# Expert-sorted tokens: gather by an inverse permutation and scatter back to token rows

### What is the reference?

```python
x = x + L0(_gn(x))        # convolutions and attention
x = x + L1(_gn(x))        # nearest of 1024 codes
x = x + L2(_gn(x))        # the layer that the change touches
x = x + L3(_gn(x))        # chained convolutions
...
# L2: xf is (4096, 256)
h = jax.nn.relu(xf @ router_w1.T + router_b1)
router_logits = h @ router_w2.T + router_b2
router_probs = jax.nn.softmax(router_logits, axis=-1)
route_prob_max = jnp.max(router_probs, axis=-1)
routes = jnp.argmax(router_probs, axis=-1)
qkv = _moe_linear(xf, routes, qkv_w, qkv_b)          # xf @ w[route].T + b[route]
...                                                  # rope, attention in 8 x 8 windows, 8 heads
of = _moe_linear(out.reshape(-1, C), routes, proj_w, proj_b)
of = of * route_prob_max[:, None]
```

### What was edited?

The route stage now stores the tokens in their own order with plain transfers, and computes the inverse permutation: for each row of the sorted order the token that belongs there (`token`) and the row to which its result goes (`row`; rows without a token get a spare row behind the 4096). For this VectorE builds one-hot matrices of the place within a slot and of the slot, and TensorE multiplies them over the 32 tiles of tokens. The first linear stage gathers its input by `token`, the projection scatters its output by `row`, and combining loads plain rows. Most transposes come behind the logits in program order, the router's second bias is added by VectorE instead of by a product, and the weights of the first linear stage load in the codebook stage. The window stage is unchanged.

```diff
             sp.dma_start(E2[:, :, :], codes.rearrange("(c p) k -> p c k", p=P)).then_inc(e_in, 16)
+            load_weights(sp)
             sp.wait_ge(zeros_set, 1)
             per = zeros.shape[1]
             count = 0
-            for rows in (Xs, Os):
+            for rows in (Os,):
                 flat = rows.rearrange("(p r) c -> p (r c)", p=P)
...
-        b2 = sb("rb2", [1, EXPERTS], F32)
+        b2 = sb("rb2", [P, EXPERTS], F32)
...
+        inrow = sb("inrow", [P, PAIRS, P], F16)
+        inslot = sb("inslot", [P, PAIRS, SLOTS], F16)
+        ids = sb("ids", [P, PAIRS, 2, SLOTS], F16)
...
+        ROW_PARTS = 4
+        EARLY = 4
+        SPLIT = 9
...
-            load_weights(sp)
-
-        @block.gpsimd
-        def _(pool):
-            pool.wait_ge(xt_ready, PAIRS // 2)
-            pool.wait_ge(pos_ready, 1)
-            for i in range(PAIRS):
-                nc.gpsimd.indirect_dma_start(out=Xs, out_offset=bass.IndirectOffsetOnAxis(ap=pos[:, i:i + 1], axis=0),
-                                             in_=XT[:, i, :], in_offset=None).then_inc(scattered, 16)
-            pool.wait_ge(scattered, 16 * PAIRS)
+            for r in range(PAIRS // 2):
+                sp.wait_ge(xt_ready, r + 1)
+                sp.dma_start(Xt[2 * r * P:2 * (r + 1) * P, :].rearrange("(j p) c -> p j c", p=P), XT[:, 2 * r:2 * r + 2, :]).then_inc(x_stored, 16)
+            sp.wait_ge(x_stored, 16 * PAIRS // 2)
...
-                transposed(2 * t)
-                transposed(2 * t + 1)
+                if t < EARLY:
+                    transposed(t)
+            for r in range(EARLY, EARLY + 2):
+                transposed(r)
...
+            def transposed(r):
+
+                if r >= 3:
+                    pe.wait_ge(xt_ready, r - 2)
+                for q in range(4):
+                    i, c = 2 * r + q // 2, q % 2
+                    last = nc.tensor.transpose(psx[:, r % 3, q * P:(q + 1) * P], xw[:, c, i * P:(i + 1) * P], ident)
+                last.then_inc(xt_done, 1)
+
             hidden(0)
             for t in range(TILES):
                 if t + 1 < TILES:
                     hidden(t + 1)
-                for r in (2 * t, 2 * t + 1):
-                    if r >= 3:
-                        pe.wait_ge(xt_ready, r - 2)
-                    for q in range(4):
-                        i, c = 2 * r + q // 2, q % 2
-                        last = nc.tensor.transpose(psx[:, r % 3, q * P:(q + 1) * P], xw[:, c, i * P:(i + 1) * P], ident)
-                    last.then_inc(xt_done, 1)
+                if t < EARLY:
+                    transposed(t)
                 pe.wait_ge(relu_done, t + 1)
                 for q in range(NT // P):
                     i = t * (NT // P) + q
                     o = psl[:, i * EXPERTS:(i + 1) * EXPERTS]
-                    nc.tensor.matmul(o, hid[:, t % 2, q * P:(q + 1) * P], w2[:, :], start=True, stop=False)
-                    last = nc.tensor.matmul(o, cst[0:1, 1, :], b2[0:1, :], start=False, stop=True)
+                    last = nc.tensor.matmul(o, hid[:, t % 2, q * P:(q + 1) * P], w2[:, :], start=True, stop=True)
                 last.then_inc(logits_done, 1)
+            for r in range(EARLY, SPLIT):
+                transposed(r)
 
             pe.wait_ge(onehot_ready, 1)
             half = PAIRS * EXPERTS
@@ -1763,6 +1780,16 @@
             for k in range(2):
                 last = nc.tensor.matmul(psc[:, k * half:(k + 1) * half], cst[:, k, :], rhs, start=True, stop=True)
             last.then_inc(count_done, 1)
+            for r in range(SPLIT, PAIRS // 2):
+                transposed(r)
+
+            pe.wait_ge(ids_ready, 2)
+            for i in range(PAIRS):
+                if i % (PAIRS // ROW_PARTS) == 0:
+                    pe.wait_ge(rows_ready, i // (PAIRS // ROW_PARTS) + 1)
+                last = nc.tensor.matmul(ps[:, 0:2 * SLOTS], inrow[:, i, :], ids[:, i, :, :].rearrange("p k j -> p (k j)"),
+                                        start=(i == 0), stop=(i == PAIRS - 1))
+            last.then_inc(found, 1)
...
+            dve.wait_ge(w_in, 16 * LOADS)
+            logits = te[3][:, :, :]
+            step(V.tensor_tensor(logits, psl[:, 0:PAIRS * EXPERTS].rearrange("p (i e) -> p i e", e=EXPERTS),
+                                 b2[:, :].unsqueeze(1).to_broadcast([P, PAIRS, EXPERTS]), ALU.add))
             step(V.tensor_reduce(out=tk[0][:, :], in_=logits, axis=AX_X, op=ALU.max))
...
-            V.tensor_copy(pos[:, :], tk[3][:, :]).then_inc(pos_ready, 1)
+            step(V.tensor_copy(pos[:, :], tk[3][:, :]))
+            step(V.tensor_copy(posi[:, 0, :], tk[3][:, :]))
+            step(V.tensor_scalar(out=posi[:, 1, :], in0=posi[:, 0, :], scalar1=P.bit_length() - 1, scalar2=None, op0=ALU.arith_shift_right))
+            step(V.tensor_copy(place[:, 1, :], posi[:, 1, :]))
+            step(V.scalar_tensor_tensor(out=place[:, 0, :], in0=place[:, 1, :], scalar=-float(P), in1=tk[3][:, :], op0=ALU.mult, op1=ALU.add))
+
+            step(V.tensor_tensor(inslot[:, :, :], count[:, 0:SLOTS].unsqueeze(1).to_broadcast([P, PAIRS, SLOTS]),
+                                 place[:, 1, :].unsqueeze(2).to_broadcast([P, PAIRS, SLOTS]), ALU.is_equal))
+            V.tensor_tensor(ids[:, :, 0, :], inslot[:, :, :], count[:, 0:PAIRS].unsqueeze(2).to_broadcast([P, PAIRS, SLOTS]),
+                            ALU.mult).then_inc(ids_ready, 1)
+            V.tensor_scalar(out=ids[:, :, 1, :], in0=inslot[:, :, :], scalar1=count[:, P:P + 1], scalar2=None, op0=ALU.mult).then_inc(ids_ready, 1)
+            for k in range(ROW_PARTS):
+                n = PAIRS // ROW_PARTS
+                part = slice(k * n, (k + 1) * n)
+                V.tensor_tensor(inrow[:, part, :], count[:, 0:P].unsqueeze(1).to_broadcast([P, n, P]),
+                                place[:, 0, part].unsqueeze(2).to_broadcast([P, n, P]), ALU.is_equal).then_inc(rows_ready, 1)
 
             step(V.tensor_tensor(tcmp[:, :, :], tilec[:, :, :], ex[1][:, :].unsqueeze(1).to_broadcast([P, SLOTS, EXPERTS]), ALU.is_ge))
             step(V.tensor_reduce(out=tsum[:, :], in_=tcmp[:, :, :], axis=AX_X, op=ALU.add))
             step(V.tensor_copy(expert[:, :], tsum[:, :]))
-
-
-def layer2_sorted_linear(nc, sem, tag, src, dst, weights, expert, ident):
+            step(V.tensor_scalar(out=spare[:, 1, :], in0=count[:, 0:SLOTS], scalar1=float(P), scalar2=count[:, P:P + 1], op0=ALU.mult, op1=ALU.add))
+            step(V.tensor_scalar(out=spare[:, 0, :], in0=spare[:, 1, :], scalar1=float(N), scalar2=None, op0=ALU.add))
+            dve.wait_ge(found, 1)
+            step(V.tensor_copy(idf[:, 0, :], ps[:, 0:SLOTS]))
+            step(V.scalar_tensor_tensor(out=idf[:, 1, :], in0=idf[:, 0, :], scalar=float(P), in1=ps[:, SLOTS:2 * SLOTS], op0=ALU.mult, op1=ALU.add))
+            step(V.tensor_scalar(out=idf[:, 2, :], in0=idf[:, 1, :], scalar1=-1.0, scalar2=0.0, op0=ALU.add, op1=ALU.max))
+            step(V.tensor_copy(token[:, :], idf[:, 2, :]))
+            step(V.scalar_tensor_tensor(out=spare[:, 1, :], in0=idf[:, 1, :], scalar=0.0, in1=spare[:, 0, :], op0=ALU.is_equal, op1=ALU.mult))
+            step(V.scalar_tensor_tensor(out=spare[:, 2, :], in0=idf[:, 1, :], scalar=-1.0, in1=spare[:, 1, :], op0=ALU.add, op1=ALU.add))
+            step(V.tensor_copy(row[:, :], spare[:, 2, :]))
...
+def layer2_sorted_linear(nc, sem, tag, src, dst, weights, expert, ident, token=None, row=None):
             def store(b, j):
+                if row is not None:
+                    return
                 sp.wait_ge(y_ready, j + 1)
                 sp.dma_start(dst[ds(j * P, P), :], y[:, b, :]).then_inc(stored[b], 16)
 
-            for b in range(XB):
-                load(b, b * P)
+            if token is None:
+                for b in range(XB):
+                    load(b, b * P)
             with sp.Fori(0, ROUNDS - 1) as r:
                 for b in range(XB):
-                    sp.wait_ge(t_done, r * XB + (b + 1))
-                    load(b, r * (XB * P) + (XB + b) * P)
+                    if token is None:
+                        sp.wait_ge(t_done, r * XB + (b + 1))
+                        load(b, r * (XB * P) + (XB + b) * P)
                     store(b, r * XB + b)
             for b in range(XB):
                 store(b, SLOTS - XB + b)
             for b in range(XB):
                 sp.wait_ge(stored[b], 16 * ROUNDS)
+
+        @block.gpsimd
+        def _(pool):
+            for j in range(SLOTS if row is not None else 0):
+                pool.wait_ge(y_ready, j + 1)
+                nc.gpsimd.indirect_dma_start(out=dst, out_offset=bass.IndirectOffsetOnAxis(ap=row[:, j:j + 1], axis=0),
+                                             in_=y[:, j % XB, :], in_offset=None).then_inc(stored[j % XB], 16)
+            for j in range(SLOTS if token is not None else 0):
+                if j >= XB:
+                    pool.wait_ge(t_done, j - XB + 1)
```

(89 more changed lines are left out.)

### What does the profiler show before the change?

How to read it: one execution, slowest core, us unless ns; L and a number is a source line. 1 busy time by engine, 2 the same in 40 slices (tenths; PEclk the granted TensorE clock), 3 DMA queues, 4 the chain that set the end, 5 groups by cost and what they waited for, 6 DMA issues and landing times. The chain is left out here.

```text
span 2516.9 us, 54857 instructions
## 1 busy us (share of the span) xinstructions
PE 2264.3 (90%) x20690; PEld 1039.8 (41%) x20691; DVE 1947.6 (77%) x2268; ACT 1418.3 (56%) x1887; POOL 282.0 (11%) x282
## 2 busy tenths in 40 slices
PE   4979999998899999999999999979973797977899
PEld 1434344443343333333333333334542466864333
DVE  5989799797899999999999999977941235834412
ACT  6242332320699999999999999923210114833522
POOL 4000000000000000000000000004513103614000
PEclk9989999999999999999999999989975898986899
DMA  5010012200700000000000000033141455443101
GB/s 217 1 27 26 17 38 55 53 1 1 156 10 11 10 11 10 11 10 11 10 11 10 11 10 11 10 137 138 33 170 49 154 179 187 143 133 119 31 1 67
DMA packets 92812, 144.18 MB, mean 57 GB/s; under 512 B 35859, under 2 KB 69651, under 8 KB 89491
## 3 DMA queue, kind: packets, MB, share of 16 engines
q1 hardware_dynamic: 83858, 111.34, 13.9%
q0 software_dynamic: 8704, 29.37, 3.7%
HBM read 88.25 MB, written 52.43 MB: 56 GB/s over the span
## 5 line engine op out<-in xcount | busy, mean ns | idle before, releaser
L1201 ACT ACTIVATE prob<-S 128x1024 f32<-128x1024 f32 x1024 | 950.6, 1070 | 60.1 <-PE S L1236 48.6
L1340 DVE TENSOR_TENSOR acc<-acc,prob 128x1024 f32<-128x1024 f32 x800 | 928.3, 1240 | 0.6 <-ACT prob L1201 0.6
L1236 PE MATMUL S<-Qst,Kst 128*32 128x512 f16 x8216 | 540.3, 380 | 22.4 <-ACT prob L1201 14.6
L1262 PE MATMUL PO<-prob,V 128*32 128x512 f32 x4096 | 531.0, 593 | 9.2 <-DVE X L1309 9.2
L1236 PEld LDWEIGHTS S<-Qst,Kst 128*32 128x32 f16 x8216 | 215.7, 97 | 469.0 <-issue 220.7
L435 PE MATMUL PT<-xflat,wreg 128*128 128x512 f16 x1440 | 316.8, 382 | 0.0
L847 DVE SCALAR_TENSOR_TENSOR X<-qpad,wd,X 128x1024 f32<-128x1024 f32 (+2 forms) x192 | 231.9, 1280 | 9.1 <-ACT X L542 8.6
L389 PE MATMUL PT<-xflat,wreg 128*128 128x512 f16 x960 | 219.9, 390 | 14.4 <-DVE wreg L788 8.2
L435 PEld LDWEIGHTS PT<-xflat,wreg 128*128 128x128 f16 x1440 | 140.3, 97 | 179.3 <-issue 7.8
L1262 PEld LDWEIGHTS PO<-prob,V 128*32 128x32 f32 x4096 | 126.3, 110 | 112.9 <-DVE X L1309 13.1
L389 PEld LDWEIGHTS PT<-xflat,wreg 128*128 128x128 f16 x960 | 93.0, 97 | 141.2 <-issue 14.2
(11 more groups left out here) (304 smaller groups left out, 2461.8 us busy)
## 6 DMA issues: line engine op xcount, KB each, us to landing
qkv_by_expert<-qkvy SPq DMA_DIRECT2D x40, 384.0 KB, 2.5
Qst<-q_parts SPq DMA_DIRECT2D x68, 128.0 KB, 2.9
Kst<-k_parts SPq DMA_DIRECT2D x32, 256.0 KB, 10.7
wreg<-L_conv_W_dram SPq DMA_DIRECT2D x2, 3200.0 KB
qkvw<-qkv_w_dram SPq DMA_DIRECT2D x2, 3072.0 KB, 14.5
tokens_by_expert<-zeros SPq DMA_DIRECT2D x5, 1024.0 KB
attended_by_expert<-zeros SPq DMA_DIRECT2D x5, 1024.0 KB
qkvxs<-tokens_by_expert SPq DMA_DIRECT2D x40, 128.0 KB, 2.2
```

The costliest lines, as they stand in the source:

```text
L1201: nc.scalar.activation(prob[:, k % PRING, :, :], S[:, k % RING, :, :], ACT.Exp, scale=SPLIT2).then_inc(exp_done, 1)
L1236: last = nc.tensor.matmul(S[r:r + HD, k % RING, hh, :], Kst[:, g * HG + h, m * P + r:m * P + r + HD], Qst[:, g, h, :], start=True, stop=True)
L1262: last = nc.tensor.matmul(PO[h * HD:(h + 1) * HD, :], V[:, m, (g * HG + h) * HD:(g * HG + h + 1) * HD], prob[:, u % PRING, h % 2, :], star ...
L1340: nc.vector.tensor_tensor(dst, a, prob[:, (g * UN + u) % PRING, :, :], ALU.add).then_inc(dve_add, 1)
```

### What were the times without the change?

| | before |
|---|---|
| median of 3 runs | 2518.89 us (2511.15 to 2526.58) |
| profiled execution, its own time | 2518.72 us |
| its span | 2516.9 us, mean granted TensorE clock 0.948 |
| TensorE / VectorE / ScalarE / GpSimd busy | 90% / 77% / 56% / 11% |
| codebook ends, route stage begins | about 1848 us |
| route stage, first linear stage, windows | to 1964 us, to 2086 us, to 2229 us |
| projection, combining | to 2289 us, to 2335 us |
| 64 transposes of tokens in the route stage (L1750) | 10.1 us busy |
| one VectorE pass over two operands of 1024 f32 (L1340) | 1240 ns |
| gather of code rows (L1457), issue to landing | 2.8 us |
| scatter of tokens (L1705), issue to landing | 2.4 us |

### What was predicted before the run?

The prediction took serial hand-overs, not an engine, to bound the kernel around the change. Its terms, 43 us (hand-over, including the logits) + 12 (combining) - 4 (projection) - 1 (weights), gave 50 us saved: 2469 us, range 2452 to 2485.

### What happened to the run time?

The edit saved 2.4% of the run time.

| | before | after |
|---|---|---|
| median | 2520.53 us (4 runs, 2511.15 to 2526.58) | 2457.81 us (4 runs, 2455.73 to 2459.0) |
| ratio | | 0.9761, 95% interval 0.9738 to 0.9783 |
| span of the profiled execution | 2516.9 us | 2457.1 us |

What follows compares the result with a forecast made beforehand.

Steps and rivals of the forecast that it cites:

- the serial scatter: Between positions and first linear stage: 32 scatters removed, so TensorE starts near 1923 in place of 1966, 43 us saved.
- The inverse permutation: Behind the positions on VectorE: small steps 1 us, passes 4 and 5 us, expert tile steps and conversions 3.5: 1904.5 to 1918.
- the first gather: Ahead of the first linear stage: about 1 us to issue and about 3 us to land, TensorE starting near 1923.
- its 40 gathers: In the first linear stage: the later gathers (1.3 us) hide under the 3 us that a slot takes.
- Combining: Last part of the layer, 46 us paced by 32 gathers: plain loads should leave about 34 us, 12 us saved.
- the projection: 60 us for 40 slots, 1.5 us each; scatters need 1.3 us of GpSimd each plus a wait: 4 us added.
- the logits: Route stage: bias products (13.5 us busy) and 12 of 16 transpose groups removed; 16 us allowing for overlap, ending near 1890.
- loading the weights beside the codebook: Codebook stage: the weights of the first linear stage now load there, 1 us added.

### Why was the prediction right, with one term mis-sized?

The forecast was 2469 us, 50 us saved; measured are 2457.8 us, 62.7 us less than before by the medians and 59.8 by the profiled executions.

**The main cause** is the serial scatter between routing and the first linear stage, and it was named and sized rightly. Before, TensorE stood idle for 53 us while VectorE finished the positions and GpSimd issued 32 scatters about 1.3 us apart, and no slot could be loaded before the last. Now VectorE computes for 12 us more which token each sorted row takes, and the first slot can start after one gather. From the positions to the first product 48.0 us became 16.2. With the scatter and the plain loads behind it put back into the changed kernel, it took 2490.3 us in place of 2457.8, so this part is worth 32.5 us, about half of the gain.

**The inverse permutation.** The forecast counted the added VectorE passes one by one and put the first gather 13.5 us behind the positions; it came after 13.5 (1898.0 to 1911.5). That the two meet so exactly is luck: the one-hot passes took 7.9 us where the forecast had 9, and 1.15 us from the last conversion to the first gather were not in it. Its sums are a little rough as well: at its own rate of 1.24 us for 1024 elements, three passes over 1280 make 4.65 us and not 4, and its parts lead to a first product at 1922 us, where it wrote 1923. The first gather was given 4 us from issue to product and took 2.8. That its 40 gathers would hide in the first linear stage was nearly right: they wait for TensorE, and the stage took 121.6 us in place of 119.8.

**Combining.** The forecast was 12 us less from plain loads, since the gathers, about 1.25 us apart, paced the stage; 45.2 us became 32.3, 12.9 less. With gathers put back, combining took 45.3 us again and the kernel 2466.1 us. For the projection, whose scatters nearly balance its slots, 4 us more were forecast and 1.6 came.

**The step that was mis-sized** is the logits: 16 us saved ahead of them by dropping 32 bias products (13.5 us busy) and moving three quarters of the transposes (7.6 us), less some overlap. The trace showed 26.4 us. These 10.4 us more are about the distance between the 50 us forecast and the 59.8 us of the profiled executions; the smaller misses nearly cancel. The transposes were worth 5 us: with them back the stretch grew from 31.7 to 36.7 us and the kernel took 2460.5 us. The bias products were worth 22.3: with them back the stretch took 54.0 us and the kernel 2480.0. The forecast took for their price the time in their own rows. It missed that the granted clock was 0.80 from 1860 to 1905 us in the kernel before, with TensorE busy all the time by its records, and that another kind of product there, 128x512, took 3.5 us for four records in some tiles and 2.0 in others. Both stood in the trace of the kernel before.

The 22.3 us split into three by the run that made the same 32 products contract over 128 rows instead of one, whose stretch took 38.5 us at a clock of 1.00 once risen and whose kernel took 2460.9 us. The products themselves cost 38.5 - 31.7 = 6.8 us (good to about 1 us: with unchanged products the stretch took 30.4 and 30.6 us in two other runs, and the kernel as a whole took only 3.1 us more). The one-row form takes 0.63 - 0.445 = 0.185 us longer for each pair at full clock, 5.9 us for 32. The remaining 54.0 - 38.5 - 5.9 = 9.6 us, a difference and not a measurement of its own, go to the lower clock, which was 0.71 from 1864 to 1906 us with the one-row products and 1.00 from 1859 to 1885 with the full ones.

Two pages bear on this. The Trainium skill, page "TensorE: Matmul & The Clock Gate", Part 1, says that the clock of TensorE is gated between 1.2 and 2.4 GHz by how busy it has been, and its rules to keep it up speak of idle gaps. The fall to 0.50 here, the level of 1.2 GHz, came in windows in which the records show no idle gap (5.00 of 5 us busy), with products over one row between the others. The ends of such records are modelled, so short pauses between products can be hidden in them, and the longer pitch of the one-row form leaves room for some: that the one-row form lowers the clock is shown by the run with 128 rows, but whether by such pauses or by the rows in use stays open. The Trainium skill, page "TensorEngine Tiling (Array Packing)", section Key Properties, says that changing the tiling mode, that is, which parts of the array work as one unit, drains TensorE. The pitch of 0.63 against 0.445 us would fit such a drain if a one-row product runs in another tiling mode than a full one, which no row here shows, and no run separates a drain from another cost of the one-row form.

**Not in the forecast:** untouched code ahead of the codebook took 5.1 us longer in the profiled execution. It took 1686.6 to 1692.1 us in the six executions with the change or a part of it, so this is scatter between executions. The forecast's 1 us for loading the weights beside the codebook did not show in the traces compared (160.3 us against 161.1), though with one part put back that stretch took up to 164.2 us; why was not followed up.

### What carries over to other kernels?

When tokens are sorted for one consumer, compute the inverse permutation and let the consumer gather slot by slot: a scatter of everything must end before the first slot, while a gather only has to stay ahead of it. Before pricing the removal of products from TensorE, read the granted clock of the stretch; below 1.00 with the engine fully busy, the products may cost far more than their own rows, and their neighbours' durations show it. A bias that was added by 32 products over one row lengthened this stretch by 22.3 us, the same products over all rows by 6.8, and one VectorE addition took 0.43 us.

### What did the runs show of the hardware that was not expected?

- TensorE's granted clock fell from 1.00 to 0.50 in windows that the records show fully busy when products over one row stood between full ones (54.0 us for the stretch), and did not when the same products used 128 rows (38.5 us).
- At full clock, a pair of a full 128x8 product and a one-row one repeats every 0.63 us, a pair of two full ones every 0.445 us.
- With the scatter put back, GpSimd's first five scatters took 2.29, 1.20, 1.28, 1.97 and 1.23 us to issue in place of 0.97, the first four beside VectorE's one-hot passes, which write 16 bits, the fifth beside the f32 passes that follow. The Trainium skill, page "SBUF — State Buffer", section "SBUF: two separate sides", says that VectorE in some modes locks GpSimd out of a shared port pair, so that it cannot write descriptors; the five slow ones, against 0.97 us for most of the rest, agree with that in kind only. Beside the fourth, from 1906.63 to 1908.60 us, VectorE ran nothing but comparisons of two operands (`inrow`) and TensorE its one-hot products, and no run here tells which of these did it.
